# Two-layer recurrent kernel: another order of work ahead of the first scan, routing behind a scan, blocks taken out a slot later

## The diff under test

Ahead of slot 0: the z product goes before the first router logits, the dt and row products before the last ones; the row product of the first pair gets bank 6 in place of the head's bank 7. ScalarE does the tanh after two of the four token copies, and its second normalisation of pair 1 after two decays. The second normalisations of pairs 2 and 3 go from VectorE to GpSimd. VectorE does the head's steps sooner, and the ten or so small steps that compute the slots and block owners (route_slots) only after slot 1, which holds the first scan. GpSimd folds the convolution weights of layer 1 behind slot 6. The first two gate weights are loaded at slots 10 and 11 and no longer ahead of slot 0. Blocks 0 to 10 are taken out of PSUM at lag 6, not 5.

```diff
--- before.py
+++ after.py
@@ -128,13 +128,16 @@
 SCATTER_AT = [k // 4 for k in range(NT)]
 UP_AT = [20 + 4 * b if b < 12 else 31 + 3 * b for b in range(BLOCKS)]
 TURN_AT, TURN_IN_AT = [at - 2 for at in UP_AT], [at - 1 for at in UP_AT]
-RELU_AT, DOWN_AT, TAKE_AT = ([at + lag for at in UP_AT] for lag in (1, 3, 5))
+RELU_AT, DOWN_AT = ([at + lag for at in UP_AT] for lag in (1, 3))
+TAKE_AT = [at + (6 if b < 11 else 5) for b, at in enumerate(UP_AT)]
 PACK_AT, LOAD_AT = ([at + lag for at in UP_AT] for lag in (-5, -5))
 STORE_AT = [at + (8 if b < BLOCKS - 2 else 6) for b, at in enumerate(UP_AT)]
 ROWS_AT = 18
+ROUTE_AT, FOLD_AT = 1, 6
 PACKS = 3
 SPLIT_AT = [30 + 8 * e for e in range(E)]
 SPLIT_LOW_AT = [at + 4 for at in SPLIT_AT]
+GATE_LOAD_AT = [10, 11] + [at - 10 for at in SPLIT_AT[2:]]
 GATHER_AT = [80, 88, 96, 115]
 TANH_AT = [85, 93, 102, 120]
 GATE_AT = [87, 95, 104, 122]
@@ -532,6 +535,10 @@
 
             return isinstance(j, int) and j == 0
 
+        def row_bank(j):
+
+            return bank[DX_BANK if first_pair(j) else HEAD_BANK]
+
         def over_e(ap):
 
             return ap.rearrange("p (k a) -> p k a", a=1).to_broadcast((128, ap.shape[1], E))
@@ -653,14 +660,11 @@
             send_rows(0, 0, 0)
             for g in range(CB_RING):
                 load_cb0(g)
-            load_gate(0)
-            load_gate(1)
 
             for s in range(PAIRS * UNITS):
                 i, u = divmod(s, UNITS)
-                for e in now(SPLIT_AT, s + 10):
-                    if e >= 2:
-                        load_gate(e)
+                for e in now(GATE_LOAD_AT, s):
+                    load_gate(e)
                 for g in range(CB_RING, PAIRS * N):
                     if s == CH0[cb_before(g)] + (4 if g < 3 * N else 3):
                         load_cb0(g)
@@ -785,12 +789,7 @@
                 variance(mv2[:, q, :, :], veps2[:, q, :], var2_ready)
 
             def second_norm(q):
-                if q < BY_ACT:
-                    negated_mean(shift2, mv2, rstd2, rstd2_ready, q, shift2_ready)
-                    return
-                dve.wait_ge(rstd2_ready.sem, rstd2_ready.at0(0, q + 1))
-                dve.wait_ge(xf_ready.sem, xf_ready.at0(0, q))
-                normalise(xf_rows[:, q, :, :], x_rows[:, q, :, :], mv2[:, q, :, :], rstd2[:, q, :], xf_ready)
+                negated_mean(shift2, mv2, rstd2, rstd2_ready, q, shift2_ready)
 
             def route_logits():
 
@@ -975,6 +974,8 @@
                     scan0(g)
                 if u == 0:
                     dve.wait_ge(delta_kept.sem, delta_kept.at0(i, 1))
+                    if i == 0:
+                        dve.wait_ge(*use0(head_read, 0, "row"))
                     dve.wait_ge(drive_ready.sem, drive_ready.at0(i, 0))
                     v.tensor_tensor(dx, bank[HEAD_BANK][:, :], xs[:, 1, :], ALU.mult).then_inc(dx_ready.sem, 1)
                 for g in now(CH0, s):
@@ -1161,21 +1162,22 @@
             for name in ("tap1", "tap2", "tap3"):
                 head0(name, 0)
             second_norm(0)
+            head0("xs", 0)
+            head0("zx", 0)
             second_stats(1)
-            head0("xs", 0)
             second_norm(1)
             second_stats(2)
-            head0("zx", 0)
+            second_norm(2)
             second_stats(3)
-            second_norm(2)
+            head0("rest", 0)
+            second_norm(3)
             route_logits()
-            second_norm(3)
-            head0("rest", 0)
+            head0("delta", 0)
             route_choice()
-            head0("delta", 0)
-            route_slots()
             for s in range(PAIRS * UNITS):
                 slot0(s)
+                if s == ROUTE_AT:
+                    route_slots()
             for u in range(FIRST_LATE):
                 slot1(0, u, late=first_late)
             for i in range(PAIRS - 1):
@@ -1207,6 +1209,13 @@
 
             def second_root(q):
                 root(veps2[:, q, :], rstd2[:, q, :], var2_ready.at0(0, q + 1), var2_ready, rstd2_ready)
+
+            def second_norm(q):
+                pool.wait_ge(shift2_ready.sem, shift2_ready.at0(0, q + 1))
+                pool.wait_ge(xf_ready.sem, xf_ready.at0(0, q))
+                for k in range(TT):
+                    last = p.tensor_scalar(xf_rows[:, q, k, :], x_rows[:, q, k, :], rstd2[:, q, k:k + 1], shift2[:, q, k:k + 1], ALU.mult, ALU.add)
+                last.then_inc(xf_ready.sem, 1)
 
             def scatter(k):
 
@@ -1428,10 +1437,13 @@
             second_root(1)
             second_root(2)
             second_root(3)
-            fold_conv()
             head0("less", 0)
+            second_norm(2)
+            second_norm(3)
             for s in range(PAIRS * UNITS):
                 slot0(s)
+                if s == FOLD_AT:
+                    fold_conv()
             for u in range(FIRST_LATE):
                 slot1(0, u, late=first_late)
             for i in range(PAIRS - 1):
@@ -1517,7 +1529,7 @@
                 if name == "row":
                     act.wait_ge(*use0(head_ps, j, "row"))
                     act.wait_ge(rows_out[0].sem, rows_out[0].at0(j, 0))
-                    a.activation(rows[:, 0, :], hb[0:96, :], ACT.Copy).then_inc(head_read.sem, 1)
+                    a.activation(rows[:, 0, :], row_bank(j)[0:96, :], ACT.Copy).then_inc(head_read.sem, 1)
 
             def head1(name, j):
                 m = tile_of(name)
@@ -1722,18 +1734,20 @@
             act.wait_ge(setup_dve.sem, setup_dve.at0(0, SETUP_DVE))
             head0("xin", 0)
             copy_x(1)
+            head0("th", 0)
             copy_x(2)
+            copy_x(3)
             second_norm(0)
-            head0("th", 0)
-            copy_x(3)
-            second_norm(1)
             head0("dt", 0)
+            head0("row", 0)
+            head0("ln", 0)
             act.wait_ge(lg0_ready.sem, lg0_ready.at0(0, 1))
             a.activation(lexp0, lg0, ACT.Exp).then_inc(lexp0_ready.sem, 1)
-            head0("row", 0)
-            head0("ln", 0)
             head0("delta", 0)
-            for g in range(AHEAD):
+            decay0(0)
+            decay0(1)
+            second_norm(1)
+            for g in range(2, AHEAD):
                 decay0(g)
             for s in range(PAIRS * UNITS):
                 slot0(s)
@@ -1783,7 +1797,8 @@
                 t.matmul(bank[UP_BANK][:, NT * E:2 * NT * E], ones128[:, :], onehot, start=True, stop=True).then_inc(rank_ps.sem, 1)
 
             def head0(name, j):
-                pe.wait_ge(head_read.sem, head_read.at0(j, BANK0.index(name)))
+                apart = first_pair(j) and name == "row"
+                pe.wait_ge(head_read.sem, head_read.at0(j, BANK0.index("dt" if apart else name)))
                 if name == "xin":
                     pe.wait_ge(xnT_read.sem, xnT_read.at0(0, j + 1))
                     pe.wait_ge(dx_ready.sem, dx_ready.at0(j, 0))
@@ -1793,7 +1808,7 @@
                 if name == "dt":
                     head_product(hb[:, :], w_dt0[:, :], xs[:, 1, :])
                 if name == "row":
-                    head_product(hb[0:96, :], w_row0[:, :], xs[:, 1, :])
+                    head_product(row_bank(j)[0:96, :], w_row0[:, :], xs[:, 1, :])
 
             def turn_block(b):
                 pe.wait_ge(blk_in[b % 2].sem, blk_in[b % 2].at0(0, 16 * (b // 2 + 1)))
@@ -2095,15 +2110,15 @@
             turn(0)
             head0("xin", 0)
             turn(1)
+            head0("z", 0)
             logits(0)
-            head0("z", 0)
             logits(1)
             turn(2)
             turn(3)
+            head0("dt", 0)
+            head0("row", 0)
             logits(2)
             logits(3)
-            head0("dt", 0)
-            head0("row", 0)
             pe.wait_ge(late_in.sem, late_in.at0(0, 16 * 3))
             rank()
             for s in range(PAIRS * UNITS):
```

## The computation

```python
# layer 0, on x of 8 x 256 tokens, 128 wide
xn = layernorm(x)
# recurrence (16 states per channel)
x_in, z = split(xn @ W_in.T)
gate = silu(conv4(x_in) + b_conv) * z
delta = softplus(gate @ W_dt.T + b_dt)
B_p, C_p = split(gate @ W_xproj.T)                # the row product
h[l] = exp(delta[l] * A) * h[l-1] + delta[l] * B_p[l] * gate[l]
y = sum_n(h * C_p) + xn
s = layernorm(y) * gamma + beta;  s = s @ W_out.T + b_out
# top-1 of 8 experts, routed
p = softmax(xn @ Wr + br);  idx = argmax(p)
t = relu(layernorm_again(xn) @ W1[idx] + b1[idx]) @ W2[idx] + b2[idx]
x = x + s * silu(t * max(p))
# layer 1: the same outline, 4 heads with 16 states each, and all 8 experts
# for every token (silu(x @ w_gate) * (x @ w_up)) @ w_down, mixed by two softmaxes
```

## Baseline

| what | value |
|---|---|
| time, median of 3 runs | 685.33 us (684.86 to 688.0) |
| profiled execution | 684.94 us, span 683.2 us |
| PE busy | 576.1 us (84%) |
| DVE busy | 585.9 us (86%) |
| ACT busy | 451.9 us (66%) |
| POOL busy | 533.4 us (78%) |
| granted TensorE clock, mean | 0.962 |

### Profiler output for the unedited kernel

The page is one execution under the profiler, slowest core; times in us unless marked ns, Lnnn a source line. Parts: engine busy times, 40 slices in busy tenths (PEclk is TensorE's granted clock), DMA queues, the critical chain, the costliest instruction groups (busy, mean ns, idle before and its releaser), DMA issues. The chain is left out here.

```text
span 683.2 us, 8361 instructions
## 1 busy us (share of the span) xinstructions
PE 576.1 (84%) x2075; PEld 331.4 (49%) x2075; DVE 585.9 (86%) x921; ACT 451.9 (66%) x708; POOL 533.4 (78%) x431
## 2 busy tenths in 40 slices
PE   3646998889638957999999799999799999799997
PEld 2411676667214423644444454444354444566674
DVE  6899887879898979997879988988989788898995
ACT  4555676866724768757786766787665887766660
POOL 3456568665884577987998899999799999799991
PEclk9998999999877989999999999999999999999999
DMA  8087988997888677776667678657676867787970
GB/s 264 23 309 229 321 315 260 305 342 234 269 266 282 200 175 182 193 199 164 168 165 204 169 192 209 184 158 201 170 198 181 214 164 184 182 213 202 231 190 17
DMA packets 71216, 142.25 MB, mean 208 GB/s; under 512 B 8352, under 2 KB 37088, under 8 KB 71168
## 3 DMA queue, kind: packets, MB, share of 16 engines
q1 hardware_dynamic: 67984, 130.74, 68.1%
q0 software_dynamic: 3184, 10.98, 4.7%
HBM read 133.23 MB, written 8.45 MB: 207 GB/s over the span
## 5 line engine op out<-in xcount | busy, mean ns | idle before, releaser
L929 DVE TENSOR_TENSOR_SCAN state<-decay,bank 128x512 f32<-128x512 f32 x128 | 155.9, 1218 | 13.4 <-POOL product L1275 5.4
L2023 PE MATMUL bank<-xw,wu 128*128 128x512 f32 x256 | 133.0, 601 | 13.7 <-DVE hid L1059 13.5
L1275 POOL TENSOR_TENSOR product<-state,CB 128x512 f32<-128x512 f32 x90 | 116.8, 1297 | 17.7 <-DVE state L929 13.9
L1277 POOL TENSOR_TENSOR product<-product 128x512 f32<-128x512 f32 x90 | 119.8, 1332 | 7.1
L1676 ACT ACTIVATE sg<-bank 128x512 f32<-128x512 f32 x128 | 75.4, 597 | 65.7 <-PE bank L1913 56.9
L2041 PE MATMUL bank<-hid,wd 128*128 128x512 f32 x192 | 99.1, 597 | 6.0 <-DVE hid L1059 6.0
L1059 DVE TENSOR_TENSOR hid<-sg,bank 128x512 f32<-128x512 f32 x128 | 84.9, 665 | 21.8 <-PE bank L2023 20.2
L1925 PE MATMUL bank<-product,early 128*128 128x512 f32 x112 | 71.7, 739 | 33.6 <-POOL product L1320 14.6
L922 DVE TENSOR_TENSOR bank<-bank,CB 128x512 f32<-128x512 f32 x128 | 88.8, 694 | 12.8 <-DMA CB<-crow 10.9
L1596 ACT ACTIVATE decay<-delta,negA 128x510 f32<-128x510 f32 x128 | 82.5, 710 | 10.7 <-DVE delta L887 5.4
L1911 PE MATMUL bank<-XH,wh 128*128 128x512 f32 x128 | 73.5, 574 | 10.5 <-ACT sg L1676 3.7
(11 more groups left out here) (240 smaller groups left out, 1117.7 us busy)
## 6 DMA issues: line engine op xcount, KB each, us to landing
CB<-crow SPq DMA_DIRECT2D x256, 256.0 KB, 4.1
CB<-crow SPq DMA_DIRECT2D x44, 512.0 KB, 5.0
cwb<-cwrow SPq DMA_DIRECT2D x32, 256.0 KB, 4.6
szm<-crow SPq DMA_DIRECT2D x11, 512.0 KB, 5.3
cwb<-crow SPq DMA_DIRECT2D x9, 512.0 KB, 5.6
xw<-Wg_dram SPq DMA_DIRECT2D x8, 256.0 KB, 4.5
wd<-Wd_dram SPq DMA_DIRECT2D x8, 256.0 KB, 5.7
wu<-Wu_dram SPq DMA_DIRECT2D x8, 256.0 KB, 4.7
```

The lines of the kernel that those rows point to most:

```text
L929: v.tensor_tensor_scan(state[:, c % RING, :], decay[:, PLACE[c], :], drive, 0.0, ALU.mult, ALU.add).then_inc(state_ready.sem, 1)
L1275: p.tensor_tensor(addend, state[:, c % RING, :], cs, ALU.mult).then_inc(state_used.sem, 1)
L1277: ins = p.tensor_tensor(product[:, m, :], product[:, m, :], addend, ALU.add)
L2023: t.matmul(bank[up_bank(i, u)][:, :], wu[:, e, 128 * f:128 * f + 128], xw[:, e % 2, :], start=True, stop=True).then_inc(up_ps.sem, 1)
```

## On the chip

The edit cost 0.84% of the run time.

| | before | after |
|---|---|---|
| median | 685.1 us | 691.22 us |
| ratio to before, 95% interval | 1 | 1.0084 [1.0061, 1.0106] |
| span of the profiled execution | 683.2 us | 688.6 us |
| first scan | 41.01 us | 34.93 us |
| first up product on sorted tokens | 71.25 us | 79.67 us |

What follows compares the result with a forecast made beforehand. It took a chain of short steps to bound the head until the first scan, VectorE to about 69 us, then TensorE. Sum: 685.3 - 1 (head) - 2 (blocks) = 682.3 us, range 678 to 686.5.

Steps and rivals of the forecast that it cites:

- the direction to which it gave 0.08: Whole kernel: slower by over 0.5%, chance 0.08; faster by over 0.5% had 0.43, within 0.5% had 0.49.
- The first scan about 6 us sooner, 2.5 us of it staying for the others: Head: routing moved behind a scan; first scan about 6 us sooner, later scans still pay for routing, 2.5 us stay.
- The 6.3 us: Head: the gain from which routing's 3.8 us were subtracted, 6.3 - 3.8 = 2.5 us staying for later scans.
- delta 4 us sooner: Head: tanh right behind the first copies, row product not waiting for ScalarE, two normalisations off VectorE; delta 4 us earlier.
- Most of this meets the wait for the first sorted block, 0 to 1 us remain: Head into first block: most of the 2.5 us meets TensorE's 3.62 us wait at 69.06; gain 0 to 1 us.
- The scatters start as before: Scatters: routing's wait of some 2.6 us for dx, drive and a scan eats nearly all of the earlier delta.
- The fold, 2.9 us on GpSimd, now stands ahead of the weights' load at 61.55: GpSimd before the first block: folded taps of 2.9 us precede its weights' load at 61.55; no separate term in the sum.
- that block arrives no sooner: First sorted block, which TensorE awaited for 3.62 us until 69.06: comes no sooner, as sixteen scatters run until 61.5.
- The way to the other side that the prediction named: Later weights and scatters, with GpSimd's normalisations slowing VectorE, bring the first block 3 us late; time 688 us.
- A later take-out gives about 2 us: Block stage: VectorE's 12.5 us of waits for down products is mostly slack; a slot later returns about 2 us.

## Looking back

### Why the prediction was wrong

The forecast was 682.3 us and the measured time 691.2: outside the range, and in the direction to which it gave 0.08.

**The main cause of the slowdown is that the fold of the convolution weights was put behind GpSimd's slot 6, where it runs only after sixteen scatters, at 61.6 to 65.4 us, while SyncE waits for it and GpSimd's load of the first block's weights stands behind it.** With the fold put back ahead of slot 0 and all else of the change kept, the kernel took 682.87 us, against 691.22 with the late fold and about 685 for the kernel before. With only the late fold and the moved gate loads put into the kernel before, it took 692.55 us.

It costs in two ways that overlap:

- SyncE. The first gate weights share a tile with a convolution row that the fold reads, so their load waits for the fold. It used to stand behind all first row loads; the change puts it at slot 10. SyncE arrives there at about 48 us and stands until 65.45 us, and the state rows of the recurrence and the first sorted block are queued behind it. VectorE waited 6.38 and 2.41 us for rows, TensorE 14.08 us for the block. The stop costs more than its own delay: the block's load goes out 4.63 us late (67.95 against 63.32), close behind the held-up loads, and the block then reaches TensorE 9.5 us after that issue and not 5.7. With the gate loads at slots 20 and 21 the kernel took 687.79 us, so undoing this part alone gives back 3.4 us.
- GpSimd. The first block's weights are asked for behind the fold, at 65.57 and not 61.55 us. With the gate loads at slots 20 and 21 they are asked for at 66.11 us; TensorE has its tokens at 65.14 us and then waits 6.52 us for these weights, to 74.06. The later request, 4.56 us, explains only part of it: in the kernel before the weights landed 4.3 us after the request, near 65.9 us, and were used at 71.25, so a request at 66.11 with the same landing would have been in time (estimate: 70.4). It took 7.95 us, with the DMA engines at a share of 1.00 against 0.70 in the kernel before. The second request of the kernel before, made at 67.46 us when the share was 0.93, took 8.4 us. Busy DMA engines and late landings go together here; which transfers do it was not tested. With the fold early and the gate loads at slots 10 and 11 the kernel took 682.87 us, 4.9 us less than this one.

In the block stage TensorE is full, so what the first block loses stays: the first up product is 8.42 us late (79.67 against 71.25), the last block 5.8 us, the span 5.4 us. The 2.6 us between 8.42 and 5.8 are regained in the block stage. The later take-out is the likely reason: with the late fold and the moved gate loads in the kernel before, where blocks are taken out at lag 5, the first up product was 6.70 us late and the last block 6.7, and nothing was regained. VectorE's waits for down products were 8.1 us in the changed kernel and 11.7 in that one, against 12.5 before.

Point by point:

- "The first scan about 6 us sooner, 2.5 us of it staying for the others": right in size. It came 6.08 us sooner and the second one 2.25 (41.34 against 43.59). The tanh's input was ready at 18.81 us in the kernel before, and it ran at 22.32: it waited for its place in the order, not for data. The 6.3 us that the 3.8 us of routing were taken from have no working, though: delta 4 us sooner and 3.8 us of routing out of the way would make 7.8. Delta came 3.88 us sooner (31.70 against 35.58) and dx 6.09 (33.39 against 39.48).
- "Most of this meets the wait for the first sorted block, 0 to 1 us remain": borne out for the reordered head alone, though the sum took the full 1 us. With the fold early and the old take-out, which leaves the reordered head, the kernel took 685.75 us, a ratio of 1.0006 with an interval of 0.9979 to 1.0034. The second scan came only 0.75 us sooner there (42.84 against 43.59), so this does not test the whole 2.5 us. "The scatters start as before" held to about 1 us: the first at 40.10 us against 38.90, since the slot numbers are formed behind the first scan, and the last ended at 61.55 against 61.24.
- "The fold, 2.9 us on GpSimd, now stands ahead of the weights' load at 61.55": the place was right and the price wrong. The sum has it at nothing. The load did have slack in the kernel before, about 5 us (landed near 65.9, used at 71.25), but the time to land did not stay what it was: 4.3 us there and 7.95 with the gate loads at slots 20 and 21.
- The step that failed outright: "that block arrives no sooner" was priced as if it also arrived no later, and the sum has no term for the gate loads at slots 10 and 11. The block reached TensorE at 77.48 us, not 69.06. The load of gate 0 waits for the fold, and the engines are not at the same slot at the same time: SyncE is at slot 10 from about 48 us (41.45 + 6.76, the end of its last issue before the stop), and GpSimd leaves slot 3 with its scatters only at 61.55. The way to the other side that the prediction named, 688 us with the first block 3 us late, had the later weights but not this stop, and was 3 us too low.
- "A later take-out gives about 2 us": right. With the fold early it was 2.9 us by the medians (682.87 with it, 685.75 without), 1.4 to 4.0 us by a 95% interval on the means.

By the Trainium skill, page "PSUM — Partial Sum Buffer", section "Engine vs sequencer instructions", the queues of ScalarE, VectorE and GpSimd are strict FIFO. GpSimd's rows agree: with slot 6 behind slot 3 the fold starts at 61.58, right behind the last scatter at 60.59. SyncE's rows show the same for its loads: from about 48.2 to 65.45 us no row load passes the waiting gate load.

### What to carry to other kernels

A slot number is a place in one engine's order, not a time. Where an instruction is moved, look for each wait in it and for each instruction behind it, and compare by the timeline when the engine reaches that place and when the awaited engine reaches its own: here they were about 48 us for SyncE's slot 10 and 61.6 for GpSimd's slot 6. A load that waits for something late belongs behind the loads that others need, or what it waits for belongs in an idle stretch that comes early; the fold had one of 5.21 us at 30 us. Nor is the time to land a constant: the same weights took 4.3 us at a DMA share of 0.70 and 7.95 us at 1.00. When two waits overlap, undoing the longer one shows only part of the loss, and moving their common cause shows all.

### What the runs showed of the hardware

VectorE's small operations stretch beside GpSimd's long ones. In the kernel after:

```profile
28.93 1.26 POOL L1251 TENSOR_TENSOR sp_x<-sp_x,sp_e 128x512 f32<-128x512 f32 x1
28.99 1.22 DVE L775 SCALAR_TENSOR_TENSOR shift<-mv,rstd 128x4 f32<-128x4 f32 x1 [0.90 <-POOL rstd L1205]
```

The same 128x4 operation took 0.16 us at 25.93 and 1.22 us here, and ended 0.02 us after GpSimd's subtraction (30.21 and 30.19). By the Trainium skill, page "SBUF — State Buffer", section "Terms", the two engines share a port pair that one of them holds for its whole instruction while the other is blocked; this row agrees. So the two normalisations that went to GpSimd (1.75 and 1.91 us, at 35.40 and 37.32) are not free for VectorE: the cast of the slot numbers beside the second took 0.35 us, against 0.17 in the kernel before. That is small here.

The granted clock was also lower in the new head, 0.50 (1.2 GHz, the lower of its two levels) from 20 to 40 us against 1.00 before. It was not what set the time: with only the late fold and the moved gate loads put into the kernel before it was 1.00 in that stretch, and the kernel took 692.55 us; with the fold early it was 0.69, and that kernel was faster than the kernel before. The clock also fell behind the long wait: TensorE ran nothing from 65 to 77 us in the changed kernel and was granted 0.50 from 77 to 80 us, against 1.00 in the kernel before; from 80 to 100 us it had 0.99 again.
